# A four-layer graph network kernel: layer norm and sums moved within the head, and far rows of the output picked on TensorE

### What is the reference?

```python
h = relu(layernorm(x)); x = x + L0(h)   # two hypergraph convolutions, PReLU
h = relu(layernorm(x)); x = x + L1(h)   # relation sum, GRU cell
h = relu(layernorm(x)); x = x + L2(h)   # GCN convolution, layer norm, ReLU
h = relu(layernorm(x)); x = x + L3(h)   # attention over four heads:
#   xt = h @ weight, viewed as (n, 4, 64); row, col = src, dst
#   alpha = softmax(leaky_relu(<xt[row], attn_l> + <xt[col], attn_r>, 0.01), over heads)
#   out[n] = sum over heads of alpha[n, head] * xt[col[n], head], repeated for the four heads
```

### Which lines change?

- In the head the aggregations begin behind the second finished tile and are spread 25 or 26 to a tile of slots. To free a PSUM bank, blocks that start before slot 112 rotate through three banks and the later ones through four; the rest of the head's small products use bank 3. The layer norm of x is done earlier, between the first one-hots, and GpSimd's 25 subtractions (`h_low`) stand ahead of the fetches of the later edge keys. The keys are turned group by group, at slots 72, 80, 88 and so on.
- In the last stage `dense_z` makes all 264 columns only for tile 0, and 4 for the other tiles. z is no longer stored. One-hots of `src` and `dst` are made by VectorE ahead of tile 3's norm, from lists that DMAs spread over the partitions.
- Behind the last product, TensorE picks the far rows by one-hot products with z of tile 0, into eight PSUM banks. One softmax serves all tiles. VectorE and ScalarE weigh the rows in groups of four tiles, and VectorE adds the four heads and adds the sum to x. If a `dst` of the first 3125 edges is 125 or more, a flag sends the data to a general path.

```diff
+def banking():
+
+
+    banks, before, last = [], [], {}
+    for n, block in enumerate(BLOCKS):
+        bank = min(range(3 if block.start < SETUP else 4), key=lambda b: last.get(b, -1))
+        banks.append(bank)
+        before.append(last.get(bank, -1))
+        last[bank] = n
+    return banks, before
+
+
+SETUP = 112
+TURNS = tuple(72 + BULK * g for g in range(GROUPS - 1))
+BANK, BEFORE = banking()
...
-    cost = [33 + WINDOWS[w].width for w in SLOT_WINDOW]
-    total, past, done, out = sum(cost[SUM_FROM:]), 0, 0, []
+    marks = [0, STOP[1] + 5] + [STOP[t] + 5 for t in range(2, TILES)]
+    share = [0, 0] + [TILES * (TILES - 1) * (t - 1) / (TILES - 2) for t in range(2, TILES)]
+    out = []
     for s in range(SLOTS):
-        if s >= SUM_FROM:
-            past += cost[s]
-            ready = TILES * sum(stop + 5 <= s for stop in STOP)
-            done = max(done, min(ready, round((TILES - 1) * TILES * past / total)))
-        out.append(done)
+        n = max(m for m, at in enumerate(marks) if at <= s)
+        part = (s - marks[n]) / (marks[n + 1] - marks[n]) if n + 1 < len(marks) else 0
+        upto = share[n] + part * (share[min(n + 1, TILES - 1)] - share[n])
+        out.append(min(TILES * sum(stop + 5 <= s for stop in STOP), round(upto)))
...
-    PART = [(0, 7), (7, 14), (14, 20), (20, 23), (23, 25)]
-    SPREAD = [(4 * n, min(4 * n + 4, TILES)) for n in range((TILES + 3) // 4)]
+    QUADS = [(t, min(t + 4, TILES)) for t in range(0, TILES, 4)]
+    FIRST = TILES - 4
+    FAR = (4, 1, 5, 6, 7, 0, 3, 2)
     indexed, out_done = k.sem("att_indexed"), k.sem("att_stored")
-    gathered = [nc.alloc_semaphore(name=f"far_gathered{n}") for n in range(len(PART))]
-    T = sems("att_", "keys numbers spread equal found shifted raised done polled")
+    T = sems("att_", "keys numbers lists hot right found picked shifted raised weights far weighed scaled done")
     al, idx = k.al, k.st_i
-    flat = k.adj[:, :, :].rearrange("p t c -> p (t c)")
-    far = flat[:, 0:4 * TILES * ZW].bitcast(F32).rearrange("p (t z) -> p t z", z=ZW)
-    spare = flat[:, 4 * TILES * ZW:4 * (TILES * ZW + 4096)].bitcast(F32)
-    near, total, mask, picked = spare[:, 0:7 * FEAT], spare[:, 1792:1792 + 7 * DH], spare[:, 2304:2304 + TILES * TILES], spare[:, 3072:3072 + 500]
+    spare = k.adj[:, :, :].rearrange("p t c -> p (t c)").bitcast(F32)
...
+            if i == 0:
+                sp.wait_ge(indexed, 64)
+                sp.wait_ge(G["acc"], NP)
+                sp.dma_start(k.CT_all[:, :, :].rearrange("p t c -> p (t c)"), d["low_rows"].rearrange("t p -> (t p)").partition_broadcast(128)
+                             ).then_inc(T["lists"], 16)
+                sp.wait_ge(G["product"], TILES)
+                sp.wait_ge(G["read"], TILES)
+                for n, sb in enumerate(lists):
+                    sp.dma_start(sb.bitcast(I32), d["dst_rows"][12 * n:min(12 * (n + 1), TILES), :].rearrange("t p -> (t p)").partition_broadcast(128)
+                                 ).then_inc(T["lists"], 16)
             if i + 2 < TILES:
                 load_x2(i + 2)
...
-            if i >= 1:
-                store_z(i - 1)
-        store_z(TILES - 1)
...
-        for n, (t0, t1) in enumerate(PART):
-            for i in range(t0, t1):
-                g.indirect_dma_start(far[:, i, :], None, d["z"][:, :], bass.IndirectOffsetOnAxis(ap=idx[:, 1, i:i + 1], axis=0)
-                                     ).then_inc(gathered[n], 16)
...
+            used = slice(0, ZW) if i == 0 else slice(FEAT + HEADS, ZW)
             for c in range(KC):
-                last = pe.matmul(k.ps[0:P, 6 + i % 2, 0:ZW], hT[i % 2][:, 0, c, :], k.Wz[:, c, :], start=(c == 0), stop=(c == KC - 1))
+                last = pe.matmul(k.ps[0:P, 6 + i % 2, used], hT[i % 2][:, 0, c, :], k.Wz[:, c, used], start=(c == 0), stop=(c == KC - 1))
             last.then_inc(C["product_z"], 1)
 
-        def spread(n):
-
-            if n >= 3:
-                pe.wait_ge(T["equal"], n - 2)
-            t0, t1 = SPREAD[n]
-            for t in range(t0, t1):
-                last = pe.matmul(k.ps[0:P, 1 + n % 3, P * (t - t0):P * (t - t0 + 1)], k.src_key[:, 1, t:t + 1].to_broadcast([P, P]),
-                                 k.ident[:, 0:P], start=True, stop=True)
-            last.then_inc(T["spread"], 1)
-
-        def find(n):
+        def right():
+
+            pe.wait_ge(C["z"], 1)
+            pe.wait_ge(T["hot"], 1)
+            for t in range(TILES):
+                pe.matmul(k.ps[0:P, 2, HEADS * t:HEADS * (t + 1)], chosen(t), z[0][:, FEAT:FEAT + HEADS], start=True, stop=True)
+            pe.wait_ge(M["voted"], 1)
+            pe.matmul(k.ps[0:1, 2, 128:130], k.ones[0:P, 0:1], k.votes[:, :], start=True, stop=True).then_inc(T["right"], 1)
+
+        def find(n, bank):
 
             for t in range(5 * n, 5 * n + 5):
-                last = pe.matmul(k.ps[0:P, 1 + n, 100 * (t - 5 * n):100 * (t - 5 * n + 1)], equal[:, t, :],
-                                 k.left[:, :, :].rearrange("p t h -> p (t h)"), start=True, stop=True)
+                last = pe.matmul(k.ps[0:P, bank, HEADS * FIRST * (t - 5 * n):HEADS * FIRST * (t - 5 * n + 1)], equal[:, t, :],
+                                 k.left[:, 0:FIRST, :].rearrange("p t h -> p (t h)"), start=True, stop=True)
             last.then_inc(T["found"], 1)
+
+        def find_last(bank):
+
+            for t in range(TILES):
+                last = pe.matmul(k.ps[0:P, bank, 16 * t:16 * (t + 1)], equal[:, t, :],
+                                 k.left[:, FIRST:TILES, :].rearrange("p t h -> p (t h)"), start=True, stop=True)
+            last.then_inc(T["found"], 1)
+
+        def gather_z(f):
+
+            free = {0: (C["read"], TILES), 1: (T["picked"], 1), 2: (T["picked"], 3), 3: (C["z"], TILES),
+                    4: (T["picked"], 4), 5: (T["picked"], 5), 6: (T["picked"], 6), 7: (T["shifted"], 1)}
+            if f < len(FAR):
+                pe.wait_ge(*free[f])
+            else:
+                pe.wait_ge(*((T["scaled"], f // 2 - 3) if f % 2 else (T["weighed"], f // 2 - 3)))
+            for t in range(2 * f, min(2 * f + 2, TILES)):
+                last = pe.matmul(k.ps[0:P, FAR[f % len(FAR)], FEAT * (t % 2):FEAT * (t % 2 + 1)], chosen(t), z[0][:, 0:FEAT],
+                                 start=True, stop=True)
+            last.then_inc(T["far"], 1)
...
-        pe.wait_ge(T["keys"], 1)
-        spread(0)
         turn_h(TILES - 2)
         dense_z(TILES - 2)
-        spread(1)
-        spread(2)
+        right()
+        pe.wait_ge(C["z"], FIRST)
+        find(0, 1)
+        find(1, 3)
+        pe.wait_ge(C["read"], TILES - 1)
+        find(2, 5)
         turn_h(TILES - 1)
         dense_z(TILES - 1)
-        for n in range(3, len(SPREAD)):
-            spread(n)
-        pe.wait_ge(C["left"], TILES)
-        pe.wait_ge(T["equal"], len(SPREAD))
-        for n in range(BATCH):
-            find(n)
-        pe.wait_ge(M["voted"], 1)
-        pe.matmul(k.ps[0:1, 0, 0:2], k.ones[0:P, 0:1], k.votes[:, :], start=True, stop=True).then_inc(T["polled"], 1)
+        pe.wait_ge(C["z"], TILES - 1)
+        find(3, 7)
+        pe.wait_ge(C["turned_out"], TILES)
+        find(4, 0)
+        pe.wait_ge(C["z"], TILES)
+        pe.wait_ge(T["picked"], 2)
+        find_last(3)
+        for f in range((TILES + 1) // 2):
+            gather_z(f)
...
+            if i == 0:
+                s.copy(z[0], k.ps[0:P, 6, 0:ZW])
+            s.copy(k.left[:, i, :], k.ps[0:P, 6 + i % 2, FEAT + HEADS:ZW]).then_inc(C["z"], 1)
...
+        act.wait_ge(T["weights"], 1)
+        for n, (t0, t1) in enumerate(QUADS):
+            if t1 - t0 > 2:
+                act.wait_ge(T["far"], 2 * n + 2)
+                if n >= 2:
+                    act.wait_ge(T["done"], n - 1)
+                for t in range(t0 + 2, t1):
+                    for h in range(HEADS):
+                        last = s.activation(scaled[n % 2][:, t - t0, DH * h:DH * (h + 1)],
+                                            k.ps[0:P, FAR[(2 * n + 1) % len(FAR)], FEAT * (t % 2) + DH * h:FEAT * (t % 2) + DH * (h + 1)], ACT.Copy,
+                                            scale=al[:, t, h:h + 1])
+                last.then_inc(T["scaled"], 1)
...
+        def one_hots():
+
+            dve.wait_ge(T["lists"], 64)
+            dve.wait_ge(T["numbers"], 1)
+            part = k.index[0:P, :]
+            v.tensor_scalar(equal, equal, part, None, ALU.is_equal)
+            for sb in lists:
+                v.tensor_scalar(sb[0:P, :], sb[0:P, :].bitcast(I32), part, None, ALU.is_equal)
+            v.tensor_tensor(here, k.number[:, 0:TILES].unsqueeze(1).to_broadcast([P, TILES, TILES]),
+                            k.src_key[:, 0, :].unsqueeze(2).to_broadcast([P, TILES, TILES]), ALU.is_equal).then_inc(T["hot"], 1)
...
+            if i == 3:
+                one_hots()
             norm_c(i)
 
-        for n, (t0, t1) in enumerate(SPREAD):
-            dve.wait_ge(T["spread"], n + 1)
```

(124 more changed lines are left out.)

### What did one profiled run look like?

How to read it: one execution, slowest core, us unless ns; L and a number is a source line. 1 busy time by engine, 2 the same in 40 slices (tenths; PEclk the granted TensorE clock), 3 DMA queues, 4 the chain that set the end, 5 groups by cost and what they waited for, 6 DMA issues and landing times.

```text
span 1347.4 us, 23283 instructions
## 1 busy us (share of the span) xinstructions
PE 1223.2 (91%) x9453; PEld 956.3 (71%) x9453; DVE 702.2 (52%) x1882; ACT 435.8 (32%) x917; POOL 193.9 (14%) x363
## 2 busy tenths in 40 slices
PE   2569999998999999999999999999999999999930
PEld 2456666667999996666888887777777778888820
DVE  6976565644555654333355551453535455445566
ACT  3755544227667641111112121222222222222200
POOL 5731000101000000000011110000000012111263
PEclk9999999999999999999999999999999999999975
DMA  4200000004111111000344420111111011111133
GB/s 163 91 1 0 2 1 1 1 1 142 63 50 50 63 62 49 1 0 1 112 167 137 152 92 25 36 40 32 36 36 36 28 32 40 36 39 35 40 88 113
DMA packets 44356, 70.51 MB, mean 52 GB/s; under 512 B 6726, under 2 KB 28581, under 8 KB 44240
## 3 DMA queue, kind: packets, MB, share of 16 engines
q1 hardware_dynamic: 36428, 53.67, 12.0%
q10 hardware_dynamic: 4132, 10.63, 2.3%
q0 software_dynamic: 3680, 4.63, 1.3%
HBM read 39.04 MB, written 29.85 MB: 51 GB/s over the span
## 4 chain that ended last, share of the span: by engine, by line
PE 83%; DVE 8%; POOL 3%; ACT 2%; DMA 2%; issue 1%; POOLq 0%; DVEq 0%; ACTq 0%
PE ps L451 37%; PE ps L1780 12%; PE ps L731 10%; PE ps L1804 3%; PE ps L698 3%; PE ps L792 3%; PE ps L794 3%; PE ps L687 2%; POOL adj L674 2%; PE ps L835 2%; PE ps L818 2%; PE ps L798 1%; PE ps L796 1%; PE ps L764 1%; DMA adj<-in_dst_rows,adj 1%
## 5 line engine op out<-in xcount | busy, mean ns | idle before, releaser
L451 PE MATMUL ps<-big,pairB 125*128 125x250 fp8e4 (+1 forms) x2600 | 302.8, 267 | 0.6 <-DVE big L1124 0.6
L451 PEld LDWEIGHTS ps<-big,pairB 125*128 125x128 f16 x2600 | 238.9, 98 | 29.9 <-issue 2.8
L1780 PE MATMUL ps<-pairA,adj 125*125 125x512 f16 x625 | 211.0, 406 | 0.0
L646 POOL TENSOR_TENSOR st<-st,mhalf 125x1 f32<-125x1 f32 x100 | 59.4, 594 | 879.1 <-DVE st L1201 879.1
L451 PE MATMUL ps<-adj,pairB 125*128 125x250 fp8e4 (+1 forms) x1300 | 146.0, 267 | 1.8 <-DVE pairB L1259 1.8
L451 PE MATMUL ps<-adj,pairA 125*128 125x250 fp8e4 (+1 forms) x1300 | 139.2, 267 | 0.0
L451 PEld LDWEIGHTS ps<-adj,pairB 125*128 125x128 f16 x1300 | 123.3, 98 | 20.0 <-DVE pairB L1259 2.0
L731 PE MATMUL ps<-pairA,adj 125*125 125x512 f16 x625 | 135.2, 379 | 0.0
L451 PEld LDWEIGHTS ps<-adj,pairA 125*128 125x128 f16 x1300 | 121.0, 98 | 19.2 <-issue 7.7
L1716 ACT ACTIVATE adj<-ps 125x450 fp8e4<-125x450 f32 (+6 forms) x191 | 95.7, 518 | 119.3 <-PE ps L1806 118.9
L1806 PEld LDWEIGHTS ps<-wih 128*128 128x128 bf16 x615 | 88.2, 144 | 60.6 <-issue 1.4
(11 more groups left out here) (251 smaller groups left out, 1747.8 us busy)
## 6 DMA issues: line engine op xcount, KB each, us to landing
t_adjTp<-big SPq DMA_DIRECT2D x25, 400.0 KB, 2.4
big<-t_adjTp ACTq DMA_DIRECT2D x25, 400.0 KB, 4.1
t_xh<-work SPq DMA_DIRECT2D x13, 256.0 KB
t_z<-big SPq DMA_DIRECT2D x25, 128.9 KB
pairB<-in_x SPq DMA_DIRECT2D x5, 640.0 KB, 11.0
t_h0p<-pairB SPq DMA_DIRECT2D x5, 640.0 KB, 2.9
work<-t_xh SPq DMA_DIRECT2D x25, 128.0 KB, 2.2
xin<-t_xh SPq DMA_DIRECT2D x25, 128.0 KB, 2.2
```

What stands on the lines that cost most here:

```text
L451: last = pe.matmul(out, src[:, j, FEAT * part + 128 * c:FEAT * part + 128 * (c + 1)], rhs(j, p), start=(j + part == 0 and not begun), stop ...
L646: g.tensor_tensor(st[:, 9:10], st[:, 8:9], k.mhalf[:, 0:1], ALU.pow).then_inc(S[rstd], 1)
L1780: last = pe.matmul(k.ps[0:P, 6 + t % 2, :], k.adj[:, j, PITCH * i:PITCH * i + P], k.pairA[:, j, :], start=(j == 0), stop=(j == TILES - 1))
```

### How fast was the old version?

| what | before |
|---|---|
| median of three runs | 1349.06 us |
| the profiled execution, its own time / its span | 1349.31 us / 1347.4 us |
| PE busy | 1223.2 us, 91% of the span |
| DVE / ACT / POOL busy | 702.2 / 435.8 / 193.9 us |
| aggregation matmuls of the head (L1780) | 625, busy 211.0 us |
| chain that ended last, by engine | PE 83%, DVE 8%, POOL 3%, ACT 2%, DMA 2% |

### What was expected?

It took TensorE as the limit in the head and graph-convolution stage, with stores, gathers and weighing filling the end. Sum: 1349 - 25 (head) - 11 (graph convolution) - 25 (end) = 1288 us, range 1268 to 1308.

### Did it help?

The kernel now needs 2.5% less time.

| what | before | after |
|---|---|---|
| median | 1349.12 us | 1315.2 us (1314.67 to 1315.82) |
| ratio | 1 | 0.9747 (95%: 0.973 to 0.9764) |
| profiled execution's span | 1347.4 us | 1312.9 us |

What follows compares the result with a forecast made beforehand.

Steps and rivals of the forecast that it cites:

- last stretch: End of the kernel: new products, pick, softmax and output groups replace 56.6 us of stores, gathers and weighing; 25 us less.
- the price of the products at the end: Around the last tile: 50 small products ahead make it about 6 us late, 50 more behind it take 6 us.
- the slower case: Starved slots cancel the early aggregations' gain and output groups run at TensorE's lower clock: 1356 us; chance of slower 0.03.
- The last pick, the softmax and the seven output groups: At the end: pick and one softmax 3 us, seven output groups on VectorE 2.9 us each, 19 us in all.
- The head: Head, TensorE the limit once aggregation starts: earlier aggregations save 38 us, less 10 and perhaps 3 us; net 25 us.
- about 180 aggregations move ahead of slot 128: Head: starting at slot 32 moves about 180 aggregation matmuls ahead, at about 0.21 added cost beside slots; 38 us less afterwards.
- 10 us back for slots at the end: Head: some 90 slots without an aggregation beside them run at 0.24 us each instead of about 0.13; 10 us lost.
- The z product: Graph-convolution stage: 264 to 4 columns for 24 tiles, 96 records from 0.27 to about 0.11 us; 15 us less.
- 4 us stall: Graph-convolution stage: VectorE's one-hots (6,900 elements, 7 us) stall TensorE once, 4 us; the stage nets 11 us.

### Why was the prediction right in direction and wrong in size?

**The main cause.** The change gained 34 us and not the 61 forecast, mainly because TensorE's clock fell from 2.4 to 1.2 GHz at the start of the new one-hot products and stayed down for nearly all of their 150 records (50 of 4 columns for the far attention sums, then 50 of 84 and 50 of 16 columns that find the near ones; each product leaves two records). They took 31.1 us (9.8 + 6.5 + 4.3 + 10.4 in the chain). With the clock kept at 2.4 GHz, by 100 columns in the two narrow groups and 20 of the 84-column records moved into an idle gap ahead, the same 150 records took 16.7 us, the kernel 1298.1 us instead of 1315.2, and its last stretch, from the last `dense_c` to the end, 53.7 us instead of 69.6.

Two falls can be told apart. The first follows idle gaps of 0.47, 0.87 and 0.46 us around lone small products. It came with 4 and with 100 columns behind the gaps, it came in a 264-column product when z was made in full (gaps of 0.47, 0.65 and 0.46 us), and it was gone in both kernels in which the 0.87 us gap was filled. A gap of this length does not always bring it: the kernel before idled 1.18 and then 0.46 us around the same kind of transpose, and its clock held. The second comes in the narrow groups: with the gap filled and the products still narrow, the clock was up when the four-column group began, fell in the middle of it, and the kernel took 1310.8 us; the same order with 100 columns kept it up. No run has the narrow groups with no gap at all ahead. With wide groups and the gap left, the clock fell for 3.4 us and came back: 1303.0 us.

**The step that failed: the price of the products at the end.** The prediction took the 50 products with the far attention sums at 6 us, and the 50 of sixteen columns at 6 us, at the price of a row of 100-column products measured at 2.4 GHz (0.11 us each). The 50 of 84 columns between them got no time in its sum. So 12 us were forecast for what took 31.1: at 2.4 GHz the third group is 5 to 6 us, and the lower clock cost 14 us more (31.1 against 16.7). These 19 us are nearly all of the 20 us by which the last stretch missed (4.5 us gained for 25 forecast). Fewer columns were treated as at worst the same price. That holds at 2.4 GHz (four-column records took 0.11 us there), but at 1.2 GHz they cost 0.2 us. A lower clock was named only in the slower case, and for the output groups. Their first products did run at 1.2 GHz, until 1285 us, but no product is in the chain behind the softmax. The rest is small. The last pick, the softmax and the seven output groups took 24.9 us from the end of the products to the last add (1279.9 to 1304.8) for 22 forecast: the operations on 100 columns cost 0.27 us each, and the first group waits for ScalarE's eight scaled copies, 1.8 us.

**The head: right in size, by errors that cancel.** It was forecast at 25 us and gave 22.4 by the traces, and 20.6 by the times with the head's changes alone (1328.3 us). The step "about 180 aggregations move ahead of slot 128" left out that the kernel before had some there as well. Aggregation matmuls from 20 to 104 us, before and then after:

```profile
L1780 PE MATMUL ps<-pairA,adj x46: 379/409/409, 86.2 to 102.5; 125*125 125x512 f16 x46
```

```profile
L1862 PE MATMUL ps<-pairA,adj x142: 378/409/667, 52.7 to 103.8; 125*125 125x512 f16 x142
```

The kernel before has all of its first 128 slots done by then. The changed kernel has 112, and 168 aggregations when it comes to slot 128. So 122 more are ahead of that slot, not 180. An aggregation adds 0.21 to 0.26 us to a slot (slots with one stand 0.36 us apart at 88 us of the kernel before, and a second one adds 0.21), which makes 26 to 32 us. Slot 128 itself starts at 112.4 us instead of 105.3, 7 us later and not 3. Net 19 to 25 us, and 22.4 came. In it is some 1.7 us of another kind: the kernel before waited 2.5 us for the one-hots of slot 128 and then ran at 1.2 GHz for 3.4 us, which the changed kernel does not (the row is of the kernel before, 0.83 is the granted clock):

```profile
100.00:110.00 10.00, 7.53 (x46) 4.52 (x44) 9.05 (x23) 4.48 (x11) 0.87 (x1) 0.83 0.00 0
```

The forecast also took 10 us back for slots at the end without an aggregation beside them, at 0.24 us each, from 74 matmuls in 9 us read as 37 bare slots. In truth the aggregations begin at 86.2 us, and 26 of those 74 are aggregations. Bare slots late in the head run at 0.105 us (timeline of the kernel after, start and duration first):

```profile
264.01 0.24 PE L1886 MATMUL ps<-whh,Wg 128*128 128x175 fp8e4 x1
...
264.12 0.24 PE L1886 MATMUL ps<-whh,Wg 128*128 128x175 fp8e4 x1
```

So nothing was to be paid back for them, and less was to be won.

**The z product: right in direction, its 4 us stall right by luck.** The narrow z was forecast at 15 us less and the one-hots on VectorE at a stall of 4 us, 11 us in sum; 7.6 us came. A z record fell from 0.27 to 0.14 us of busy time, not to 0.11, which makes each tile's turn 0.54 us shorter (from 7.35 to 6.81 us for one tile to the next). The turn with the one-hots took 10.8 us instead of 6.8, the 4 us forecast. But the one-hots took VectorE 4.5 us and not 7, and TensorE idled only 2.1 us. The rest is the clock, which fell behind that gap for 3.4 us in all (granted clock 0.88 and 0.95):

```profile
1100.00:1110.00 10.00, 7.88 (x60) 6.58 (x58) 9.30 (x21) 1.13 (x3) 4.36 (x4) 0.88 0.05 15
1110.00:1120.00 10.00, 10.00 (x83) 8.72 (x82) 4.43 (x17) 2.32 (x5) 2.00 (x5) 0.95 0.09 28
```

With full z put back the kernel took 1324.0 us, 9 us more. That turn then took 9.2 us against 7.35: TensorE idled 1.6 us, and the clock held.

**Slower than before** never came near. VectorE turned to the keys of slot 128 at 102.2 us instead of 97.0; no run tells whether GpSimd's subtractions or the three banks did that. TensorE did not wait for them: from 100 to 110 us it was busy for 10.00 of 10 us.

### What carries over to other kernels?

- Before pricing a new run of short products by a row of similar ones, look at the granted clock of that row and at what will stand before and among the new ones. Here a product with 25 times fewer columns cost twice as much because it ran at the lower clock, and adding useless columns took 12 us off.
- When a change takes work away from TensorE, as the transposing products here, check the gaps that open around the last dependent steps. Work that is ready anyway can go there: moving two groups ahead gave 4 us with the narrow groups and 5 us with the wide ones.
- Count every group of the new work in the sum. One of three groups of 50 records got no time in this one.
- Count what an interval holds before deriving a price from it; a count divided by a time is a price only if the kinds in it are known.

### What did the runs show of the hardware that was not expected?

- TensorE's clock fell to 1.2 GHz while the engine was recorded busy without a break, in records of 4 columns, and again in records of 16 columns; with 100 columns in the same places it stayed at 2.4 GHz, or came back. With 84 columns it stayed up where it was up, but it did not come back in 6.5 us of such records after the change (1256.7 to 1263.3); with full z it came back in them, behind a 264-column product.
- Idle time of 2.5 us (head of the kernel before, at 102.9) and of 2.1 us (the changed kernel, at 1104.5) was followed by a stretch at 1.2 GHz, idle time of 1.6 us (the kernel with full z, at 1105.4) was not. But 0.47, 0.87 and 0.46 us close together were, and 1.18 and 0.46 us in the kernel before were not.
- The one-hots cost less than the estimate: 6,875 elements in 4.5 us, for 7 estimated. The longest of them is from the timeline of the kernel after (start and duration first):

```profile
1102.26 1.84 DVE L1239 TENSOR_SCALAR CT<-CT,index 125x3125 f32<-125x3125 f32 x1
```

  That is 0.59 ns per element, against 1.2 ns for the adds of the output, which have two tensor sources (1024 elements in 1.23 us). The Trainium skill, "VectorE: DVE Perf Modes", section "Mode 2×_2P — use both read ports for one tensor", says that an operation with one tensor source can send both halves of it through at once. The trace agrees with a factor of two.
